# A separate first stage of a fused transformer kernel is laid into the block of the mixer that follows it

## What was changed

The first stage is no longer a phase of its own: its code stands at the head of each engine's program in the mixer's block, without a barrier between. All loads but three small ones are issued by SyncE, in this order: step weights, x group 0, sum masks, x groups 1 to 3, projection weights in four pieces of 512 columns, small constants, output weights. The splitting of the weights goes by these pieces, all low parts on GpSimd. The arrays of the first stage are laid into buffers that the mixer fills later (`u`, the second slot of `xbc`, `gate`, `decay`, `cb`, `y` and others). All of x stays in `u`, so the mixer doesn't load groups 2 and 3 again. The scratch is laid out with the heads outermost. `conv_w` comes in the layout of the chip.

```diff
-            steps_phase(nc, ins, keep, scratch)
             mixer_phase(nc, ins, keep, scratch, u, ternary)
...
-        scratch = {"parts": nc.dram_tensor("parts_scratch", [CHUNKS, H, 3, P], BF16).ap()}
+        scratch = {"parts": nc.dram_tensor("parts_scratch", [H, CHUNKS, 3, P], BF16).ap()}
...
+        x_raw = u[:].rearrange("p c r -> p (c r)")[:, 0:KD * TOKENS].rearrange("p (g k t) -> p g k t", g=TILES, k=KD)
+        late_slot = xbc[:, 1].rearrange("p j t -> p (j t)")
+        w_raw = late_slot[:, 0:KD * 2048].rearrange("p (q k c) -> p q k c", q=4, k=KD)
...
         @block.sync
...
-                if 2 <= i + 2 < TILES:
-                    g = i + 2
-                    wait(sp, x_lo_ready, g - 2)
-                    sp.dma_start(x_in[:], x_src[:, :, g * GROUP:(g + 1) * GROUP]).then_inc(x_raw_in, 16)
...
+            sp.dma_start(w_step[:], ins["w_stepT"].rearrange("(k p) h -> p k h", p=P)).then_inc(w_step_in, 16)
+            load_x(0)
+            sp.dma_start(sum_masks[:], ins["sum_masks"]).then_inc(masks_in, 16)
+            for g in range(1, TILES):
+                load_x(g)
+            for k in range(4):
+                sp.dma_start(w_raw[:, k], ins["w_projT"].rearrange("(k p) c -> p k c", p=P)[:, :, k * 512:(k + 1) * 512]).then_inc(w_in[k], 16)
...
+            sp.dma_start(wo_raw, ins["w_outT"].rearrange("(k p) c -> p k c", p=P)).then_inc(wo_in, 16)
+            for g in range(TILES):
+                sp.wait_ge(parts_ready, g + 1)
+                sp.dma_start(scratch["parts"][:, C4 * g:C4 * (g + 1)], parts[g]).then_inc(parts_out, 16)
+            sp.wait_ge(consts_in, 64)
+            sp.wait_ge(parts_out, 16 * TILES)
             for i in range(-1, SPAN + 1):
                 body(i)
...
         @block.tensor
...
                     if j == 0 and g >= 2:
-                        pe.wait_ge(x_lo_ready, g - 1)
+                        pe.wait_ge(x_lo_ready, g + 1)
+                    if g == 0 and j % 4 == 0:
+                        pe.wait_ge(w_lo_ready, j // 4 + 1)
...
+            pe.wait_ge(w_step_in, 16)
+            logs(0)
+            logs(1)
+            pe.wait_ge(masks_in, 16)
+            for g in range(TILES):
+                if g + 2 < TILES:
+                    logs(g + 2)
+                pe.wait_ge(dt_ready, g + 1)
+                if g >= 2:
+                    pe.wait_ge(rest_ready, g - 1)
+                for c in range(C4):
+                    mm = nc.tensor.matmul(step_sums[g % 2][0:H, c * P:(c + 1) * P], dt[:, C4 * g + c, :], sum_masks[:, 0, :],
+                                          start=True, stop=True)
+                mm.then_inc(step_sum_done, 1)
+            pe.wait_ge(x_lo_ready, 2)
+            pe.wait_ge(rows_in, 32)
             run(pe, body)
...
         @block.scalar
...
+            x_high(0)
+            signs(0)
+            for g in range(TILES):
+                if g + 1 < TILES:
+                    signs(g + 1)
+                act.wait_ge(one_plus_ready, g + 1)
+                nc.scalar.activation(lg[:, g % 2], w1[:, g % 2], ACT.Ln).then_inc(ln_done, 1)
+                if g >= 1:
+                    high(g - 1)
+            w_high(0)
+            high(TILES - 1)
+            for k in range(1, 4):
+                w_high(k)
+            x_high(1)
+            act.wait_ge(wo_in, 16)
+            nc.scalar.activation(wo_hi[:], wo_raw, ACT.Copy).then_inc(wo_hi_ready, 1)
+            act.wait_ge(halved, 3)
             act.wait_ge(init, 6)
...
         @block.gpsimd
...
+            x_low(0)
+            for k in range(4):
+                cols = slice(k * 512, (k + 1) * 512)
+                pool.wait_ge(w_hi_ready, k + 1)
+                nc.gpsimd.tensor_tensor(w_lo[:, :, cols], w_raw[:, k], w_hi[:, :, cols].bitcast(F32), ALU.subtract).then_inc(w_lo_ready, 1)
+            x_low(1)
+            pool.wait_ge(wo_hi_ready, 1)
+            nc.gpsimd.tensor_tensor(wo_lo[:], wo_raw, wo_hi[:].bitcast(F32), ALU.subtract).then_inc(wo_lo_ready, 1)
+            pool.wait_ge(rows_in, 32)
```

More of the change, by code:

```diff
@@ L110, in inverse_deviation @@
         newton_step(nc, link, v, y, t)
[L113 to L255, removed]
-                v.wait_ge(exp_done, g + 1)
-                nc.vector.tensor_scalar(w1[:, g % 2], e[:, g % 2], 1.0, None, ALU.add).then_inc(one_plus_ready, 1)
-                v.wait_ge(one_plus_ready, g + 1)
-                nc.vector.scalar_tensor_tensor(minus_rest[:, g % 2], w1[:, g % 2], -1.0, e[:, g % 2], ALU.add, ALU.subtract).then_inc(rest_of_e, 1)
-            def split(g):
-                k = g % 2
-                v.wait_ge(high_ready, g + 1)
-                rs = rest[:, k].rearrange("h (c s) -> h c s", c=C4)
-                hi, mid, lo = (parts[:, g, :, n, :] for n in range(3))
-                nc.vector.tensor_tensor(rs, sums[0:H, k].rearrange("h (c s) -> h c s", c=C4), hi, ALU.subtract).then_inc(rest_ready, 1)
-                v.wait_ge(rest_ready, g + 1)
-                nc.vector.tensor_copy(mid, rs).then_inc(mid_ready, 1)
-                v.wait_ge(mid_ready, g + 1)
-                nc.vector.tensor_tensor(lo, rs, mid, ALU.subtract).then_inc(parts_ready, 1)
-            one_plus(0)
-            for g in range(groups):
-                if g + 1 < groups:
-                    one_plus(g + 1)
-                v.wait_ge(ln_done, g + 1)
-                v.wait_ge(rest_of_e, g + 1)
-                nc.vector.tensor_tensor(lg[:, g % 2], lg[:, g % 2], minus_rest[:, g % 2], ALU.subtract).then_inc(ln_sum, 1)
-                v.wait_ge(ln_sum, g + 1)
-                nc.vector.tensor_tensor(dt[:, C4 * g:C4 * (g + 1)], by_chunk(positive[:, g % 2]), by_chunk(lg[:, g % 2]), ALU.add).then_inc(dt_ready, 1)
-                if g >= 1:
-                    split(g - 1)
-            split(groups - 1)
-            v.wait_ge(hi_ready, 2)
-            nc.vector.tensor_tensor(keep["w_lo"][:, 1], w_raw[:, 1], keep["w_hi"][:, 1].bitcast(F32), ALU.subtract).then_inc(lo_ready, 1)
-            v.wait_ge(wo_hi_ready, 1)
-            nc.vector.tensor_tensor(keep["wo_lo"][:], wo_raw[:], keep["wo_hi"][:].bitcast(F32), ALU.subtract).then_inc(lo_ready, 1)
@@ L305, in mixer_phase @@
         dt, x_hi, x_lo = (keep[n] for n in ("dt", "x_hi", "x_lo"))
-        x_in = b.sb("x_in", [P, KD, GROUP])
+        w_step = b.sb("w_step", [P, KD, H])
         xbc = b.sb("xbc", [P, 2, CONV, WIDTH])
@@ L340, in mixer_phase @@
             "y_ready yt_done gated yg_hi_ready yg_lo_ready out_done res_done bn_done stat_done stage_done stage_read out_read inverse_ready d_ready mags_ready mags_done limits_ready").split())
+        (w_step_in, masks_in, small_in, wo_in, rows_in, halved, log_done, signs_ready, step_exp_done, one_plus_ready, rest_of_e, ln_done,
+         ln_sum, dt_ready, step_sum_done, high_ready, rest_ready, mid_ready, parts_ready, parts_out, w_hi_ready, w_lo_ready,
+         wo_hi_ready, wo_lo_ready) = (b.sem(n) for n in (
+            "w_step_in masks_in small_in wo_in rows_in halved log_done signs_ready step_exp_done one_plus_ready rest_of_e ln_done "
+            "ln_sum dt_ready step_sum_done high_ready rest_ready mid_ready parts_ready parts_out w_hi_ready w_lo_ready "
+            "wo_hi_ready wo_lo_ready").split())
+        x_raw_in = [b.sem(f"x_raw_in{k}") for k in range(TILES)]
+        w_in = [b.sem(f"w_in{k}") for k in range(4)]
+        consts_in = b.sem("consts_in")
         parts_in = [b.sem(f"parts_in{k}") for k in range(2)]
         res_in = [b.sem(f"res_in{k}") for k in range(2)]
-        x_raw_in = b.sem("x_raw_in")
         ternary_in = [b.sem(f"ternary_in{k}") for k in range(3)]
@@ L352, in mixer_phase @@
         y_turn = ps_off[:].rearrange("t h p -> t (h p)")
+        C4, W = 4, 4 * H
+        x_raw = u[:].rearrange("p c r -> p (c r)")[:, 0:KD * TOKENS].rearrange("p (g k t) -> p g k t", g=TILES, k=KD)
+        late_slot = xbc[:, 1].rearrange("p j t -> p (j t)")
+        w_raw = late_slot[:, 0:KD * 2048].rearrange("p (q k c) -> p q k c", q=4, k=KD)
+        wo_raw = late_slot[:, KD * 2048:KD * 2048 + 4 * D].rearrange("p (k c) -> p k c", k=4)
+        rest = late_slot[0:H, KD * 2048 + 4 * D:KD * 2048 + 4 * D + 2 * GROUP].rearrange("h (k t) -> h k t", k=2)
+        early_parts = (gate[0:H, 1].rearrange("h j t -> h (j t)").bitcast(BF16),
+                       decay[0:H].rearrange("h i t c -> h (i t c)").bitcast(BF16))
+        parts = [early_parts[g // 2][:, (g % 2) * C4 * 3 * P:(g % 2 + 1) * C4 * 3 * P].rearrange("h (c n s) -> h c n s", c=C4, n=3)
+                 for g in range(TILES)]
+        two = lambda t: t.rearrange("p (k c) -> p k c", k=2)
+        cb_flat, y_flat = cb[:].rearrange("p k g s -> p (k g s)"), y[:].rearrange("p k h e -> p (k h e)")
+        positive, magnitude = two(cb_flat[:, 0:2 * W]), two(cb_flat[:, 2 * W:4 * W])
+        minus_rest, w1 = two(y_flat[:, 0:2 * W]), two(y_flat[:, 2 * W:4 * W])
+        e, lg = two(b_tok[:]), two(x_dec[:].rearrange("p h e -> p (h e)"))
+        a_log = ps_decay
+        step_sums = (ps_diag, ps_turn)
```

(115 more changed lines are left out.)

## What the kernel has to compute

```python
xBCzA = jnp.einsum('bld,ed->ble', input_, in_proj_w)      # 256 -> 1536 + 512 + 64
xBC, z, A_log = ...                                       # split of the columns
xBC = silu(causal_conv4(xBC) + conv1d_bias)               # x, B, C
dt = jax.nn.softplus(A_log)                               # one step size per token and head
y = ssd_chunk_scan(x, -dt, B, C, 128) + D * x / dt        # chunks of 128 tokens, cumulated decays
out = (y * silu(z + z_bias)) @ out_proj_w.T
x = layernorm(input_ + out)                               # then FFN, attention, experts
```

## Where the time went without the edit

| what | us |
|---|---|
| time, median of 3 runs | 833.28 (831.4 to 834.17) |
| the profiled execution's own time | 827.57 |
| its span, slowest core (core 0) | 825.8 |
| the other cores' spans | 816.8 to 825.6 |
| busy in the span: PE / DVE / ACT / POOL | 650.4 / 601.8 / 369.3 / 322.4 |

### Profiler output for the unedited kernel

How to read it: one execution, slowest core, us unless ns; L and a number is a source line. 1 busy time by engine, 2 the same in 40 slices (tenths; PEclk the granted TensorE clock), 3 DMA queues, 4 the chain that set the end, 5 groups by cost and what they waited for, 6 DMA issues and landing times. The chain is left out here.

```text
span 825.8 us, 14385 instructions; the slowest of 8 cores (816.8 to 825.8 us)
## 1 busy us (share of the span) xinstructions
PE 650.4 (79%) x5258; PEld 511.4 (62%) x5258; DVE 601.8 (73%) x1227; ACT 369.3 (45%) x661; POOL 322.4 (39%) x275
## 2 busy tenths in 40 slices
PE   2825797969988899798988529997799786668993
PEld 2723574657766667576666427886688664447882
DVE  0679689995999959996778548786696565736555
ACT  0435475635755466654654314432478411223220
POOL 0060057535664456654687513000264322502331
PEclk9999899987988899987999757999799767769998
DMA  8200000001000000000400050000432000000000
GB/s 254 75 13 28 1 13 5 13 11 36 13 12 3 12 10 14 13 6 10 128 15 19 8 169 0 1 1 1 147 119 93 9 2 0 1 5 1 1 1 26
DMA packets 35701, 26.60 MB, mean 32 GB/s; under 512 B 18232, under 2 KB 32244, under 8 KB 35376
## 3 DMA queue, kind: packets, MB, share of 16 engines
q1 hardware_dynamic: 31360, 21.43, 8.9%
q10 hardware_dynamic: 4272, 4.26, 1.9%
HBM read 24.35 MB, written 1.31 MB: 31 GB/s over the span
## 5 line engine op out<-in xcount | busy, mean ns | idle before, releaser
L682 POOL TENSOR_TENSOR mix_decay<-mix_decay,mix_cb 128x512 f32<-128x512 f32 x128 | 170.4, 1354 | 45.6 <-ACT mix_cb L620 27.2
L736 DVE SCALAR_TENSOR_TENSOR mix_xbc<-mix_ps_proj,keep_conv_w,mix_xbc 128x512 f32<-128x512 f32 x144 | 108.0, 750 | 7.4 <-ACT mix_xbc L641 3.1
L613 ACT ACTIVATE mix_decay<-mix_ps_decay 128x1024 f32<-128x1024 f32 x64 | 65.6, 1025 | 58.9 <-PE mix_ps_decay L475 56.8
L73 PE MATMUL mix_ps_proj<-keep_x_hi,keep_w_hi 128*128 128x512 f32 x128 | 65.1, 509 | 28.6 <-PEq L67 15.6
L431 PE MATMUL mix_ps_misc<-mix_decay,mix_x_blocks 128*32 128x128 f32 x1024 | 43.3, 289 | 25.8 <-ACT all_u L658 14.3
L816 DVE TENSOR_TENSOR mix_state<-mix_state,mix_sums 64x256 f32<-64x256 f32 x64 | 45.6, 712 | 16.3 <-PE mix_ps_off L559 15.0
L74 PE MATMUL mix_ps_proj<-keep_x_lo,keep_w_hi 128*128 128x512 f32 x128 | 55.3, 432 | 0.0
L75 PE MATMUL mix_ps_proj<-keep_x_hi,keep_w_lo 128*128 128x512 f32 x128 | 55.0, 430 | 0.0
L73 PEld LDWEIGHTS mix_ps_proj<-keep_x_hi,keep_w_hi 128*128 128x128 f32 x128 | 26.8, 210 | 44.2 <-DVE mix_xbc L736 19.9
L641 ACT ACTIVATE mix_xbc<-mix_ps_proj,keep_conv_b,keep_conv_w 128x512 f32<-128x512 f32 x48 | 37.3, 777 | 36.1 <-PE mix_ps_proj L75 36.1
L696 POOL TENSOR_TENSOR mix_d_over_dt<-mix_d_over_dt,keep_d_row 128x64 f32<-128x64 f32 x16 | 5.1, 321 | 121.8 <-DVE mix_d_over_dt L800 121.8
(11 more groups left out here) (391 smaller groups left out, 1915.7 us busy)
## 6 DMA issues: line engine op xcount, KB each, us to landing
sum_gu_raw<-w_gate_up SPq DMA_DIRECT2D x8, 512.0 KB, 4.0
keep_mov<-parts_scratch SPq DMA_DIRECT2D x192, 4.0 KB
steps_w_raw<-w_projT ACTq DMA_DIRECT2D x2, 1024.0 KB, 9.1
steps_xT<-xT SPq DMA_DIRECT2D x4, 512.0 KB, 16.8
mix_x_res<-x SPq DMA_DIRECT2D x16, 128.0 KB, 2.1
sum_d_raw<-w_down SPq DMA_DIRECT2D x8, 256.0 KB, 4.3
keep_stat<-parts_scratch SPq DMA_DIRECT2D x96, 8.0 KB
mix_x_in<-xT SPq DMA_DIRECT2D x2, 512.0 KB, 4.2
```

The costliest lines, as they stand in the source:

```text
L73: nc.tensor.matmul(out, l_hi, r_hi, start=first, stop=False)
L613: nc.scalar.activation(decay[:, m % 2], ps_decay[:], ACT.Exp).then_inc(exp_done, 1)
L682: mm = nc.gpsimd.tensor_tensor(d4[:, t], d4[:, t], cb[:, sc % 2, g:g + 1, :].broadcast_to([P, 8, Q]), ALU.mult)
L736: mm = nc.vector.scalar_tensor_tensor(to, ps_proj[:, tile % 2], conv_w[:, j, 3 - d:4 - d], to, ALU.mult, ALU.add)
```

## Measured

Faster: a run takes 1.6% less time than it did.

| | before | after |
|---|---|---|
| time, median (range) | 833.72 us (831.4 to 834.35, 4 runs) | 820.25 us (817.44 to 822.03, 4 runs) |
| ratio, 95% interval | | 0.984 (0.9805 to 0.9876) |
| profiled span, mean of the eight cores | 822.1 | 810.1 |

The change is 13.5 us faster, 10.3 to 16.3 by the interval.

What follows compares the result with a forecast made beforehand. In the head, up to the first projection, nothing overlaps, so its loss should reach the end: the projection moves from 54.2 to 43 us, and 833.3 - 11 gives 822 us, range 818 to 827.

Steps and rivals of the forecast that it cites:

- First step, x lands earlier: Head, step matmuls: start at 6 to 7 us instead of 14.95, the unchanged step chain moving 8.5 us forward.
- Second step, the stretch behind the sums: Last sums to first projection, 15.5 us before: GpSimd's five pieces take 13 to 16 us, TensorE starts near 43 us.
- The split by quarters doesn't shorten TensorE's wait: Before the first projection: TensorE waits for the second x piece, which GpSimd reaches only behind all four weight quarters.
- VectorE's share of the splitting, moved to GpSimd, eats most of the barrier's gain: Behind the last sums: this move eats most of what barrier and x_blocks zeroing free by leaving the path; no separate size.
- The way in which it could have been slower: Mixer's per-chunk loads, scratch rows 12 KB apart: 0.9 us late at 16 chunks adds 14 us, near 836; slower 0.03.

## Afterwards

### Why the prediction was right

**The size.** It was forecast that the first projection would move from 54.2 to 43 us and that the 11 us would reach the end: 822 us. It moved from 54.5 to 43.5 us in the mean of the cores, and the kernel took 820.25 us instead of 833.72. The 2.5 us that the time fell beyond this are inside the measurement's interval (10.3 to 16.3 us), and the profiles have only 11.4 us at the last decay matmul and 12.0 at the end of the span.

**The main cause.** The larger part of the gain is the order of the loads: x no longer shares the DMA engines with the weights. With the projection and output weights loaded beside x again, and nothing else changed, the first projection came 5.7 us later, of the 11.0 us gained there, and the kernel took 825.5 us. The second part is the barrier with what it waited for: with a meeting of all engines put back alone, the projection came 3.6 us later; the kernel took 822.0 us, which can't be told from the 816.9 to 822.0 of the changed kernel. With both put back it took 829.4 us, against 831.0 of the kernel before on the same chip, a ratio of 0.998 (0.9945 to 1.0012): in the time nothing is left of the gain that can be told from noise. At the first projection the two together give 7.7 of the 11.0 us; the other 3.3 us no run assigned to a cause.

**First step, x lands earlier: right, its size somewhat too large.** A start of the step matmuls at 6 to 7 us was forecast, from 2.5 us of transfer at the rate before, 235 GB/s, and a fixed delay; it was 8.1 us in the mean, 6.4 to 9.7 by core. The mean rate was the wrong figure for the first microseconds: on core 3 the loads moved 43 GB/s up to 3 us and 130 GB/s from 3 to 6 us. The forecast gave no figure for the fixed delay; a load of 64 KB, issued first, landed 2.1 to 3.0 us after its issue. The forecast shift of the chain by 8.5 us was 7.4 at its last sums. That x was late because of its neighbours in the DMA engines is shown by the run with the weights beside it: x took 15.7 us to land instead of 9.4, median of its four loads in the mean of the cores. But the neighbours are not all of it. With the weights beside x again 3.2 of the 6.6 us gained at the start were lost, and 5.7 of the 7.4 us at the last sums; for the rest, which the forecast put down to them too, no cause was found. That the chain itself is unchanged holds nearly: from its start to its last sums it is 22.4 us before and 21.6 after.

**Second step, the stretch behind the sums: right in mechanism, too small in size.** From the last sums to the first projection 15.5 us were read, from the end of those sums on core 0, and about 13 forecast; counted from their start, in the mean of the cores, 17.4 us became 13.8, a gain of 3.6 where some 2.5 were forecast. The errors of about 1 us in the two steps cancel in the sum, which is chance. TensorE was said to wait for GpSimd's second x piece behind four weight quarters, five pieces in 13 to 16 us: the trace has just that releaser and 12.6 us from the first piece's start (32.41) to the last one's end (45.05) on the slowest core, a little under the range.

**The split by quarters doesn't shorten TensorE's wait: right.** With TensorE waiting only for the first x piece it started at 33.5 us. But the forecast looked at TensorE alone. That start, 10 us earlier, moved the first convolution tile by just 3.1 us, because ScalarE stands at the output weights, which land at 41 to 43 us. The time was 818.9 us, not to be told from that of the changed kernel. As long as TensorE's start is near 43 us the two ends meet, and the forecast could read the one for the other.

**VectorE's share of the splitting, moved to GpSimd, eats most of the barrier's gain: right.** With two of the four quarters back on VectorE TensorE started at 38.9 instead of 43.5 us. From the last sums to there it is then 8.9 us, after 17.4 before the change and 13.8 with it: of some 8.5 us, 4.9 were eaten. The single run took 816.3 us, which is no gain clear of noise.

**The way in which it could have been slower did not occur.** The scratch rows 12 KB apart were feared to make the per-chunk loads late. ScalarE's waits for the matmuls on these rows sum up to 57.0 us after (core 2) and 56.8 before (core 0), TensorE shows no wait for the loads, and the stretch from the first projection to the last decay matmul kept its 403 us.

### What to carry to other kernels

Where the first loads fill the DMA engines, as here at a share of 0.85 with nothing computed, all queues share them: weights in a second queue cost x 6 us. What is needed first belongs alone in front. After that, look not only at the engine whose idle time ends last, but at what its consumer waits for; here a load that the mixer needs much later held ScalarE's first tile, and freeing TensorE by 10 us brought 3 us there. Look also whether the DMA engines are busy while a late load is waited for: here their share was 0.13 just as it was issued. Where a barrier goes, read what it waited for: the order in which each engine walks through its list takes its place.

### What the runs showed of the hardware

The loads start slowly; all eight cores start together here, and no run had fewer. Busy time by stretch on core 3 of after (window, length, busy us of each engine, granted clock, DMA share, GB/s):

```profile
0.00:3.00 3.00, 0.00 (x0) 0.00 (x0) 0.62 (x2) 0.87 (x1) 1.99 (x5) 1.00 0.25 43
3.00:6.00 3.00, 0.00 (x0) 0.00 (x0) 0.00 (x0) 0.41 (x1) 0.00 (x0) 1.00 0.77 130
6.00:9.00 3.00, 0.31 (x2) 0.34 (x2) 0.00 (x0) 0.42 (x1) 0.17 (x1) 1.00 0.97 295
```

By 9 us some 1.4 MB had moved (3 us times the sum of the three rates), but the first 0.58 MB, step weights and x group 0, was there for TensorE only at 8.7 us. So a sum of bytes over the mean rate of a long stretch gives too early a landing. A part of the gap can be a delay between the last byte and the landing: even the load of 64 KB at the head of the queue took 2.1 us on this core. Whether the loads behind moved along with x as well, and what makes the start slow, was not isolated.

Whether VectorE is held up by a busy GpSimd depends on where its operands lie. The timeline of core 2 of after, three operations on an idle neighbour and the same three while GpSimd subtracts without a pause, from 34.97 to 45.05 us:

```profile
28.65 0.68 DVE L680 TENSOR_TENSOR mix_xbc<-mix_ps_turn,mix_gate 64x512 f32<-64x512 f32 x1
29.36 0.42 DVE L682 CAST mix_gate<-mix_xbc 64x512 bf16<-64x512 f32 x1
29.81 0.68 DVE L684 TENSOR_TENSOR mix_gate<-mix_xbc,mix_gate 64x512 bf16<-64x512 f32 x1
...
35.23 0.67 DVE L680 TENSOR_TENSOR mix_xbc<-mix_ps_turn,mix_decay 64x512 f32<-64x512 f32 x1
35.94 1.86 DVE L682 CAST mix_decay<-mix_xbc 64x512 bf16<-64x512 f32 x1
37.83 2.71 DVE L684 TENSOR_TENSOR mix_decay<-mix_xbc,mix_decay 64x512 bf16<-64x512 f32 x1
```

The cast and the subtraction with both operands in SBUF go from 0.42 to 1.86 and from 0.68 to 2.71 us; the one that reads PSUM stays at 0.67.

The Trainium skill, page "SBUF — State Buffer", section "SBUF: two separate sides", says that VectorE and GpSimd share a pair of ports under an exclusive lock, which VectorE takes in its two-port mode or, against a GpSimd operation that reads SBUF, with two inputs in SBUF. The trace agrees, down to the operation that isn't held up.
